# Attention sums moved by eight transfers inside SBUF, in a macaron block on one core

### What is the reference?

```python
def attn(x, Wqkv, bqkv, Wo, bo):
    qkv = (x @ Wqkv.T + bqkv).reshape(B, 16, S, 24)
    q, k, v = jnp.split(qkv, 3, axis=-1)
    scores = jnp.einsum('bhsd,bhtd->bhst', q, k) * (1.0 / math.sqrt(8))
    vals = jnp.einsum('bhst,bhtd->bhsd', softmax(scores), v)
    return vals.reshape(B, S, 128) @ Wo.T + bo

x = x + 0.5 * ffn(layernorm(x))   # 8 experts, the best 2 of each token
x = x + attn(layernorm(x))
x = x + 0.5 * ffn(layernorm(x))
```

### Which lines change?

The sums no longer pass through the memory tensor att_hop. SyncE issues eight transfers from o_sb to nd, one for each head block and each of values and divisors, with eight source partitions of 2 KB each. They stand where the store stood in the queue, ahead of the refill of qz's last block and the store of q and k. The copy to o_sb now waits for these transfers of the tile before.

```diff
-            def out_write(it, c):
-                sp.wait_ge(a_o, tile_no(it, c) + 1)
-                wait(sp, a_nd, tile_no(it, c) * 32)
-                sp.dma_start(att_hop, o_sb[:, :]).then_inc(a_ohop, 16)
-
-            def out_read(it, c):
-                n = tile_no(it, c)
-                sp.wait_ge(a_ohop, n * 16 + 16)
-                wait(sp, a_vals, n)
-                src = att_hop.rearrange("(b k d) (g t) -> k (d g) b t", b=NB, k=4, g=G)
-                for k in range(2):
-                    sp.dma_start(nd[:, k, :].rearrange("p (b t) -> p b t", b=NB), src[k]).then_inc(a_nd, 16)
+            def out_turn(it, c):
+                n = tile_no(it, c)
+                sp.wait_ge(a_o, n + 1)
+                wait(sp, a_vals, n)
+                for b in range(NB):
+                    for k in range(2):
+                        rows = slice(32 * b + 8 * k, 32 * b + 8 * k + 8)
+                        sp.dma_start(nd[:, k, BLK * b:BLK * (b + 1)],
+                                     o_sb[rows, :].rearrange("d (g t) -> d g t", g=G)).then_inc(a_nd, 16)
...
                 if ok(c - 1):
-                    out_write(it, c - 1)
+                    out_turn(it, c - 1)
                 if ok(c + 2):
                     fill_qz(it, c + 2, 3)
                 if ok(c + 3):
                     qk_write(it, c + 3)
-                if ok(c - 1):
-                    out_read(it, c - 1)
...
-                wait(act, a_ohop, n * 16)
+                wait(act, a_nd, n * 128)
                 act.activation(o_sb[:, :], PVB[:, :], ACT.Copy).then_inc(a_o, 1)
...
-                dve.wait_ge(a_nd, n * 32 + 32)
+                dve.wait_ge(a_nd, n * 128 + 128)
                 dve.reciprocal(nd[:, 1, :], nd[:, 1, :]).then_inc(a_rec, 1)
```

### What does the profiler show before the change?

How to read it: one execution, slowest core, us unless ns; L and a number is a source line. 1 busy time by engine, 2 the same in 40 slices (tenths; PEclk the granted TensorE clock), 3 DMA queues, 4 the chain that set the end, 5 groups by cost and what they waited for, 6 DMA issues and landing times.

```text
span 580.4 us, 10911 instructions
## 1 busy us (share of the span) xinstructions
PE 513.2 (88%) x3434; PEld 347.2 (60%) x3434; DVE 341.8 (59%) x747; ACT 352.1 (61%) x640; POOL 256.8 (44%) x419
## 2 busy tenths in 40 slices
PE   6758999999997999999999999998785999999970
PEld 5327888878784444444444444443443788888860
DVE  5783333457455788888888888882167333333335
ACT  2635555544556887777777777779621655555530
POOL 4944767665645333333333332003012466666630
PEclk8767999999998999999999999999966999999995
DMA  8670111524232344444444444411220111111206
GB/s 301 201 219 23 47 55 42 129 50 110 57 86 52 98 113 111 112 113 114 108 105 111 115 115 106 106 32 31 66 60 14 33 51 46 46 47 47 86 30 181
DMA packets 107574, 51.80 MB, mean 89 GB/s; under 512 B 72768, under 2 KB 94656, under 8 KB 107520
## 3 DMA queue, kind: packets, MB, share of 16 engines
q1 hardware_dynamic: 99424, 39.42, 26.0%
q0 software_dynamic: 4992, 10.23, 5.7%
q10 hardware_dynamic: 3104, 1.45, 0.9%
HBM read 30.63 MB, written 20.32 MB: 88 GB/s over the span
## 4 chain that ended last, share of the span: by engine, by line
PE 62%; DVE 19%; DMA 7%; issue 5%; POOL 3%; ACT 2%; ACTq 0%; DVEq 0%; SPq 0%; POOLq 0%
PE PVB L1276 10%; PE ST L1212 10%; PE S L1246 9%; DVE mx L1053 8%; PE ST L1194 6%; PE ST L1196 5%; PE ST L1195 5%; PE ST L1261 5%; PE ST L1203 5%; DMA big<-x_tok,idx 3%; DMA x_sb<-in_x 2%; POOL y_tok L519 2%; DVE hot_r L932 2%; PE PVB L1189 2%; PE ST L1097 1%
## 5 line engine op out<-in xcount | busy, mean ns | idle before, releaser
L1053 DVE TENSOR_REDUCE mx<-S 128x1 f32<-128x512 f32 x256 | 170.2, 682 | 37.7 <-PE S L1246 35.8
L739 ACT ACTIVATE big<-ST 128x1024 f32<-128x1024 f32 x128 | 129.4, 1026 | 45.5 <-PE ST L1261 35.0
L1246 PE MATMUL S<-stack,qz 128*128 128x512 f32 x256 | 112.5, 447 | 10.5 <-DVE mx L1053 9.8
L519 POOL DMA_INDIRECT y_tok<-big,idx x78 | 77.0, 988 | 67.2 <-ACT big L703 63.5
L513 POOL DMA_INDIRECT big<-x_tok,idx x78 | 79.3, 1017 | 42.9 <-issue 22.1
L1246 PEld LDWEIGHTS S<-stack,qz 128*128 128x128 f32 x256 | 48.1, 189 | 83.8 <-issue 39.8
L982 DVE TENSOR_TENSOR big<-ST,big 128x512 f32<-128x512 f32 x78 | 53.9, 691 | 62.6 <-PE ST L1196 58.1
L1261 PE MATMUL ST<-stack,kz 128*128 128x512 f32 x256 | 84.7, 413 | 2.7 <-ACT big L739 1.8
L1212 PE MATMUL ST<-w_exp,turned 128*128 x624 | 82.8, 276 | 1.2 <-ACT big L703 1.1
L697 ACT ACTIVATE turned<-ST 128x512 f32<-128x512 f32 x78 | 46.6, 597 | 51.9 <-PE ST L1203 50.8
L1212 PEld LDWEIGHTS ST<-w_exp,turned 128*128 128x128 f32 x624 | 75.8, 192 | 2.0 <-issue 2.0
(11 more groups left out here) (152 smaller groups left out, 594.2 us busy)
## 6 DMA issues: line engine op xcount, KB each, us to landing
stack<-qk_hop SPq DMA_DIRECT2D x16, 512.0 KB, 4.2
qk_hop<-qk_hl SPq DMA_DIRECT2D x96, 64.0 KB
big<-in_w_gate_up SPq DMA_DIRECT2D x4, 1024.0 KB, 12.0
att_hop<-o_sb SPq DMA_DIRECT2D x16, 256.0 KB, 2.0
qz<-qk_hop SPq DMA_DIRECT2D x64, 48.0 KB
x_tok<-xn_v SPq DMA_DIRECT2D x8, 256.0 KB, 2.3
w_exp<-in_w_down SPq DMA_DIRECT2D x8, 256.0 KB, 4.6
yg<-y_tok SPq DMA_DIRECT2D x16, 128.0 KB
```

The lines of the kernel that those rows point to most:

```text
L519: pool.indirect_dma_start(y_tok, bass.IndirectOffsetOnAxis(ap=idx[:, j, 1:2], axis=0), y_out[:, j % 2, :], None).then_inc(q.stored[j % 2], 16)
L739: act.activation(prob[:, cp, b, :, :].rearrange("p c s -> p (c s)"), ST[k % 2][:, :], ACT.Exp, scale=HD ** -0.5).then_inc(a_exp, 1)
L1053: dve.tensor_reduce(mx[:, c % 2, u:u + 1], SB[u % 2][:, :], X, ALU.max).then_inc(a_max, 1)
L1246: pe.matmul(SB[u % 2][:, :], qz[:, b, P * ch:P * (ch + 1)], k_st(r), start=True, stop=True).then_inc(a_s, 1)
```

### What were the times without the change?

| | |
|---|---|
| median of three executions | 580.72 us |
| the profiled execution's own time | 582.47 us |
| its span | 580.4 us |
| TensorE matmul busy | 513.2 us (88%) |
| VectorE busy | 341.8 us (59%) |
| ScalarE busy | 352.1 us (61%) |
| GpSimd busy | 256.8 us (44%) |
| store of o_sb: 16 issues, 256 KB each, median to landing | 2.0 us |
| reads into nd: 32 issues, 64 KB each, median to landing | 2.3 us |

### What was expected?

The prediction took the TensorE-VectorE hand-over to bound the tiles, so only the last tile's hop counted: between half a microsecond won and 0.7 us lost. It forecast 580.5 us, 8 times in 10 between 577.5 and 583.5 us.

### Faster or slower?

New time over old: 1.0047, so close to no change.

The changed kernel is slower by a little: 583.06 us against 580.72 us (medians of 13 runs each). Estimated from all of these runs the ratio is 1.0047, with a 95% interval of 1.0026 to 1.0068, that is 1.5 to 3.9 us. Single runs of one kernel differ by some 6 us, so what follows reads stages of the traces rather than whole spans.

A forecast was written before the change was run, and what follows sets the result against it.

The forecast's parts named there:

- What bounds the tiles, and that a hop of the sums is absorbed in the turns: Steady attention, 215 to 395 us: the TensorE-VectorE hand-over bounds tiles; the reciprocal lost only 0.4 us to the sums' transfer.
- The issue: SyncE's queue each tile: eight new issues at 0.38 us, 3.0 us in all, about 1.7 us more than before.
- The last tile: Only there is the hop on the path: 5.0 to 6.2 us from store to reciprocal, against 5.5 us before.
- What is late in the queue costs nothing: Behind the new issues: qz refill and q/k store move back some 3 us; users come over 7 us later; cost nothing.
- The rival of the prediction: Issues near 0.6 us, late qz refill costing 0.3 us a tile, tail 2 us longer: 587 us; slower by over 0.5%, chance 0.13.

### Why was the prediction wrong?

The measured 583.06 us lies inside the stated range of 577.5 to 583.5 us, near its upper end. That says little for the reasoning: the forecast was no change, from 580.5 us, and the loss is clear of noise.

**What bounds the tiles, and that a hop of the sums is absorbed in the turns.** The prediction said that nothing in the steady turns waits for the sums. Right: between 215 and 395 us VectorE waited 0.4 us for them before, and not at all after. But this speaks of the sums, not of the queue that carries them.

**The issue.** The prediction took 0.38 us for each new issue, from the refill of qz with 0.39 us, so 3.0 us for eight and a queue fuller by 1.7 us. This is the step that failed first. An issue took 0.60 us (median and shortest of 128), with 0.04 us between two: 5.2 us a turn, 2.2 us more than reckoned. The nearest kin stood in the trace of before: the one other transfer from SBUF to SBUF, ScalarE's small one of the negated row maxima, 16 rows and 8 KB, took 0.55 us to issue. With that, eight would have been 4.4 us. Why this form takes longer to issue than a store of 128 rows (0.35 us) was not tried and stays open.

**The last tile.** The prediction saw that only the last tile has the hop of the sums on the path, from its first transfer to the reciprocal, and gave 5.0 to 6.2 us for it against 5.5 us before. The place was right, the size was not: 7.35 us against 5.61 us, since seven issues of 5.37 us go ahead of the landing of the eighth. About half of the 1.74 us, 0.83 us, is the plain price of issues in series (seven at 0.64 us with their gaps and 1.96 us for the eighth make 6.44 us); the other 0.88 us is one issue of the seven that took 1.48 us while a 16 KB transfer of the queue of kind "instruction" was under way. This was no single accident: in all four kernels that sent the last tile by eight issues in one queue the sixth took 1.06 to 1.62 us, each beside such a transfer. The landing was mis-sized the other way by little: 1.96 us from the start of the issue, where 2 to 3.2 us plus the issue had been allowed. **This is the main cause of the measured loss: the eight issues in one queue ahead of the last tile's reciprocal, 1.74 us of some 2.7 us (0.47%).** The kernel before with the last tile alone sent by eight transfers had a hop of 7.12 us and was slower by 0.42% (0.17 to 0.66%); with that tile alone put back to memory the hop was 5.15 us, though the gain in time (1.0022 instead of 1.0047) is inside the noise. Four of the issues moved to a second queue brought it to 4.60 us, so it is issue in series and not slow landing (the kernel gained nothing by it, 1.0067, as ScalarE's next copy was held by 3 us).

**What is late in the queue costs nothing.** The prediction took the refill of the fourth head block and the store of q and k, which stand right behind the train, gave them over 7 us of slack, and counted nothing. No wait for these two shows in the trace after (in one of the six kernels run besides, a score product stood 0.5 us for a refill of qz). The step failed because it stopped there: everything behind them in the same queue is late too, and two of those had no such slack. The gather of the expert rows came 9.0 to 9.95 us after the sums' first transfer instead of 5.8 to 7.0 us, and GpSimd waited for it nine times (9.6 us). Behind GpSimd, VectorE's statistics came up to 0.39 us late in five turns, and the turns, from the first transfer of the sums of tile 0 to that of tile 13, took 1.11 us longer. With the queue of before these turns took 193.25 and 193.03 us; with the train and the gather behind it 194.36, 195.33 and 194.64 us; with the gather moved ahead 193.37 us in one kernel, and 194.11 us in another, where the load of q and k was late instead. Four transfers more a turn made it 210.30 us. So with eight issues the gather and the load have no slack left. What this second cause adds to the time, about 1 us, is shown by traces alone, one of each kernel: the ratios of the kernels with and without it overlap.

**The rival of the prediction.** Its way to a slower kernel took 0.6 us for an issue and 2 us more in the last tile, which was nearly right (0.60 us and 1.74 us). The reason that it gave, rings filled by small pieces, is shown by nothing: the shortest issue was as long as the median. Its price in the turns, 0.3 us a tile by the refill of qz, named the wrong transfer, and its 587 us was too much.

**The saving.** The traffic did fall, from 51.80 to 47.60 MB and the packets of SyncE's queue from 26.0% to 23.8% of the DMA engines' time, but it bought no time: between 215 and 395 us the DMA engines were busy 0.43 of the time before and 0.37 after, and the turns got no shorter.

### What carries over to other kernels?

Count what a queue issues, not what it moves: a transfer that is cut in eight is paid by its issues in series, and where a result stands at the end of a pipeline that train is on the path in full. Take the time of an issue from a transfer of the same kind (the same two memories, the same few rows), and follow the queue to its end: each transfer behind the new ones needs its own slack looked up, from issue to the first wait of its user. The Trainium skill (DMA: Bandwidth & Descriptors, Rules for kernel authors) says to coalesce small transfers, as under 64 KB one pays mostly overhead; this case agrees, with 1.96 us to land the last 16 KB and 1.98 us to land 256 KB before.

### What did the runs show of the hardware that was not expected?

Issue times in one queue differ by the form of the transfer and not by its bytes: 0.35 us for 256 KB from 128 rows to memory, 0.36 to 0.51 us for most reads of 64 KB in 512 pieces from memory into nd, 0.55 us for 8 KB inside SBUF, 0.60 us for 16 KB from 8 rows to 128 inside SBUF. On ScalarE's queue the same transfer took 0.66 to 0.81 us.

Single issues were longer, as the sixth of the last tile's eight with 1.06 to 1.62 us in four kernels. Between 195 and 425 us the eight traces have 52 issues of SyncE over 1.0 us, of six forms. Beside each of the 52 a 16 KB transfer on the queue of kind "instruction" was under way, and the issue ended 0.34 to 0.45 us after it. There are 31 such transfers in the whole span, before as after, about one in each turn of attention. That the transfer holds the issue up is argued from this timing; no run tested it, and whose instructions it brings the trace does not say.
